# The last turn of a recommendation tower by halves of 128 samples, its last transfers on three queues, and layer 3 in four column groups

**Profile.** How to read it: one execution, slowest core, us unless ns; L and a number is a source line. 1 busy time by engine, 2 the same in 40 slices (tenths; PEclk the granted TensorE clock), 3 DMA queues, 4 the chain that set the end, 5 groups by cost and what they waited for, 6 DMA issues and landing times.

```text
span 383.4 us, 14123 instructions
## 1 busy us (share of the span) xinstructions
PE 337.1 (88%) x6176; PEld 312.0 (81%) x6176; DVE 251.8 (66%) x191; ACT 187.9 (49%) x327; POOL 252.1 (66%) x263
## 2 busy tenths in 40 slices
PE   0758758798999998999989999999999999999667
PEld 0758647798979987898979997998889997999465
DVE  2989773997439792797539792897379763963310
ACT  2466433366344743466434743475345643465322
POOL 2878877777777777777777777777777777700000
PEclk9969988899899999999999999999999999999959
DMA  6982533225233423234233433334233523210000
GB/s 245 396 243 70 166 126 104 74 81 151 62 97 101 112 89 84 80 90 144 64 90 99 117 82 103 83 93 122 68 96 90 147 58 94 75 27 9 21 13 0
DMA packets 22819, 38.96 MB, mean 102 GB/s; under 512 B 6920, under 2 KB 11664, under 8 KB 22800
## 3 DMA queue, kind: packets, MB, share of 16 engines
q1 hardware_dynamic: 14316, 21.24, 17.3%
q0 software_dynamic: 8192, 16.79, 16.6%
q10 hardware_dynamic: 292, 0.67, 0.5%
HBM read 35.52 MB, written 0.01 MB: 93 GB/s over the span
## 4 chain that ended last, share of the span: by engine, by line
PE 79%; issue 6%; DVE 5%; DMA 4%; ACT 2%; SPq 2%; ACTq 1%
PE psT L285 18%; PE psT L286 17%; PE psG L318 15%; PE psM L346 7%; PE psM L334 5%; PE psM L335 4%; PE psM L339 4%; DMA ids<-lookup_ids 4%; PE psT L299 4%; PE psG L299 3%; DVE onehot L428 3%; PE psM L354 2%; DVE table_low L453 1%; SPq L169 1%; ACT gsb L546 1%
## 5 line engine op out<-in xcount | busy, mean ns | idle before, releaser
L267 POOL DMA_INDIRECT rows<-tbl,idx x256 | 251.3, 982 | 83.9 <-issue 76.5
L428 DVE TENSOR_TENSOR onehot<-psI,row_number 128x2048 fp32r<-128x2048 f32 x80 | 178.6, 2282 | 36.2 <-ACT psI L509 22.1
L285 PE MATMUL psT<-onehot,table_high 128*128 128x256 f32 x640 | 162.7, 293 | 20.8 <-DVE table_low L453 12.3
L286 PE MATMUL psT<-onehot,table_low 128*128 128x256 f32 x640 | 159.7, 289 | 0.0
L285 PEld LDWEIGHTS psT<-onehot,table_high 128*128 128x128 f32 x640 | 126.7, 198 | 24.8 <-issue 18.1
L286 PEld LDWEIGHTS psT<-onehot,table_low 128*128 128x128 f32 x640 | 126.9, 198 | 0.0
L527 ACT ACTIVATE vecT<-psT 128x256 f32<-128x256 f32 x80 | 55.6, 698 | 67.3 <-PE psT L286 64.9
L318 PE MATMUL psG<-vecT 128*27 128x27 f32 x4096 | 59.3, 195 | 15.8 <-issue 8.4
L409 DVE COPY gsb<-psG 27x432 f32<-27x432 f32 x64 | 38.8, 606 | 51.0 <-PE psG L318 45.5
L318 PEld LDWEIGHTS psG<-vecT 128*27 128x27 f32 x4096 | 48.3, 105 | 28.8 <-issue 25.4
L546 ACT ACTIVATE gsb<-psG 27x432 f32<-27x432 f32 x64 | 33.3, 521 | 54.7 <-PE psG L318 49.4
(11 more groups left out here) (28 smaller groups left out, 171.1 us busy)
## 6 DMA issues: line engine op xcount, KB each, us to landing
ids<-lookup_ids SPq DMA_DIRECT2D x40, 256.0 KB, 3.9
rows<-tbl,idx POOLq DMA_INDIRECT x256
stage<-tbl SPq DMA_DIRECT2D x7, 512.0 KB, 11.0
stage<-w_terms SPq DMA_DIRECT2D x5, 256.0 KB, 2.7
gsb<-tbl SPq DMA_DIRECT2D x2, 512.0 KB, 7.5
terms<-dense_t SPq DMA_DIRECT2D x8, 128.0 KB, 2.5
terms<-gsb SPq DMA_DIRECT2D x15, 39.0 KB
terms<-gsb SPq DMA_DIRECT2D x15, 36.0 KB
```

Source lines behind the costliest of these rows:

```text
L267: pool.indirect_dma_start(out=rows[b][:, s, :], out_offset=None, in_=table, in_offset=bass.IndirectOffsetOnAxis(ap=idx[:, 2 * turn + b, s: ...
L285: pe.matmul(o, table_high[u][:, k, :], hot, start=k == 0, stop=False)
L286: last = pe.matmul(o, table_low[u][:, k, :], hot, start=False, stop=k == BLOCKS - 1)
L428: dve.tensor_tensor(onehot[u % HOTS][:, :, :], psI[n][:, u % 2, :].unsqueeze(1).to_broadcast([P, BLOCKS, SPAN]), row_number[:, :].unsqueez ...
```

**Timings so far.**

| what | value |
|---|---|
| time, median of 3 (lowest to highest) | 384.8 us (384.4 to 385.14) |
| the profiled execution, its time and its span | 385.19 us, 383.4 us |
| PE (TensorE) busy | 337.1 us, 88% |
| DVE (VectorE) busy | 251.8 us, 66% |
| ACT (ScalarE) busy | 187.9 us, 49% |
| POOL (GpSimd) busy | 252.1 us, 66% |
| granted TensorE clock, 352 to 360, 360 to 370, 370 to 384 us | 1.00, 0.65, 0.87 |
| PE busy in these three stretches | 8.00, 3.17, 10.73 us |
| layer 3's first and last matmul before the tail | 111.8 and 359.4 us |

**Reference program.**

```python
e = jnp.stack([tbl_0[ids[:, 0]], ..., tbl_25[ids[:, 25]]], axis=1)      # 2048 x 26 x 128
combined = jnp.concatenate([dense[:, None, :], e], axis=1)               # 2048 x 27 x 128
interactions = jnp.einsum('bfd,bgd->bfg', combined, combined)
z = jnp.concatenate([dense, interactions[:, iu0, iu1]], axis=1)          # iu0, iu1: upper triangle
h = jnp.concatenate([z, dense], axis=1)                                  # 2048 x 607
h = jnp.maximum(h @ W_top1 + b_top1, 0.0)                                # 607 -> 512
h = jnp.maximum(h @ W_top2 + b_top2, 0.0)                                # 512 -> 256
y = h @ W_top3                                                           # 256 -> 1
```

**Patch.** Layer 3 (`layer3`) computes each quarter of the 256 samples in a column group of its own, 64 columns in each, and `y` becomes 4 rows of 64 on partitions 0, 32, 64 and 96. This holds for all turns. In the last turn the three layers' first two run by halves of 128 samples: ScalarE and VectorE make half 0's high and low terms ahead of their moves of the second gram, TensorE computes layers 1 and 2 of half 0 and then those of half 1, in two alternating banks, and layer 3 comes at the end for both. The last nine transfers go on three queues: three on GpSimd's, two on ScalarE's, four on SyncE's. ScalarE moves `y` of the turn before ahead of its two transfers and stores it behind them.

```diff
@@ -81,7 +81,7 @@
         rows = [sbuf(f"rows{b}", [P, GATHERS, D]) for b in range(2)]
         vecT = sbuf("vecT", [P, SPAN, VECTORS])
         terms = sbuf("terms", [P, 2, TERMS, P])
-        y = sbuf("y", [1, SPAN])
+        y = sbuf("y", [P, SPAN // QUADS])
         w2s = sbuf("w2s", [P, CHUNKS1, HIDDEN2])
         w3s = sbuf("w3s", [P, CHUNKS2])
         b1s = sbuf("b1s", [P, CHUNKS1])
@@ -129,7 +130,15 @@
         SPREAD = 16 * TRIPLES
-        SP_TRIPLES = 5
+        ACT_TRIPLES, POOL_TRIPLES = [4, 5], [0, 1, 2]
+        SP_TRIPLES = [t for t in range(TRIPLES) if t not in ACT_TRIPLES + POOL_TRIPLES]
+        LAST = (TURNS - 1) * STEPS
+        HALF_STEPS = CHUNKS1 + CHUNKS2
+        def last_bank(step):
+            return psM[(step + 1) % 2][:, 0:P]
         block = ctx.enter_context(nc.Block())
@@ -168,12 +177,12 @@
         def load_table(queue, n):
             queue.dma_start(item(n)[0], lookup_tables[n]).then_inc(item_in[n], 16)
-        def spread_triple(queue, b, t):
+        def spread_triple(queue, b, t, done=None):
             flat = "p j s -> p (j s)"
             queue.dma_start(terms[OFFSET[t]:OFFSET[t] + HEIGHT[t], b, 0:COLS, :].rearrange(flat),
                             gsb[ROWS * b:ROWS * b + HEIGHT[t], COLS * t:COLS * (t + 1), :].rearrange(flat))\
-                 .then_inc(spread_in[b], 16)
+                 .then_inc(spread_in[b] if done is None else done, 16)
         @block.sync
         def _(sp):
@@ -269,6 +278,11 @@
                             in_offset=bass.IndirectOffsetOnAxis(ap=idx[:, 2 * turn + b, s:s + 1], axis=0),
                         ).then_inc(gathered[b][k], 16)
+            pool.wait_ge(scalar_gram, 2 * TURNS)
+            pool.wait_ge(vector_gram, 2 * TURNS)
+            for t in POOL_TRIPLES:
+                spread_triple(pool, 1, t, pool_spread_in)
         @block.tensor
         def _(pe):
             def look_up(turn, u, first=False):
@@ -348,11 +362,14 @@
                 if chunks[-1] == CHUNKS1 - 1:
                     last.then_inc(mlp_ready, 1)
-            def layer3(m):
+            def layer3(m, moved=None):
+                n = SPAN // QUADS
                 for k in range(CHUNKS2):
-                    pe.wait_ge(mlp_moved, m * STEPS + CHUNKS1 + k + 1)
-                    last = pe.matmul(psM[0][0:1, 0:SPAN], w3s[:, k:k + 1], h2[:, k, :],
-                                     start=k == 0, stop=k == CHUNKS2 - 1)
+                    pe.wait_ge(mlp_moved, m * STEPS + CHUNKS1 + k + 1 if moved is None else moved)
+                    for q in range(QUADS):
+                        last = pe.matmul(psM[0][ROWS * q:ROWS * q + 1, 0:n], w3s[:, k:k + 1],
+                                         h2[:, k, q * n:(q + 1) * n], start=k == 0, stop=k == CHUNKS2 - 1)
                 last.then_inc(mlp_ready, 1)
             pe.wait_ge(ident_ready, 1)
@@ -395,13 +412,47 @@
                 gram(1)
                 layer3(turn - 1)
             last_turn = TURNS - 1
-            for c in range(CHUNKS1):
-                layer1(last_turn, c)
-            pe.wait_ge(mlp_moved, last_turn * STEPS + CHUNKS1)
-            for c in range(CHUNKS2):
-                layer2(last_turn, c, range(CHUNKS1))
-            layer3(last_turn)
+            def bank_free(step):
+                if step:
+                    pe.wait_ge(mlp_moved, LAST + step - 1)
+                return last_bank(step)
+            def half_layer1(b, c):
+                if c == 0:
+                    pe.wait_ge(high_ready, last_turn * 2 + b + 1)
+                o = bank_free(b * HALF_STEPS + c)
+                w = slice(c * P, (c + 1) * P)
+                for j in range(TERMS):
+                    pe.matmul(o, w1_high[:, j, w], terms_high[:, b, j, :], start=j == 0, stop=False)
+                    pe.matmul(o, w1_low[:, j, w], terms_high[:, b, j, :], start=False, stop=False)
+                if c == 0:
+                    pe.wait_ge(low_ready, last_turn * 2 + b + 1)
+                for j in range(TERMS):
+                    last = pe.matmul(o, w1_high[:, j, w], terms_low[:, b, j, :], start=False, stop=j == TERMS - 1)
+                last.then_inc(mlp_ready, 1)
+            def half_layer2(b, c):
+                step = b * HALF_STEPS + CHUNKS1 + c
+                o = bank_free(step)
+                for k in range(CHUNKS1):
+                    if c == 0 and k == CHUNKS1 - 1:
+                        pe.wait_ge(mlp_moved, LAST + step)
+                    last = pe.matmul(o, w2s[:, k, c * P:(c + 1) * P], h1[:, k, b * P:(b + 1) * P],
+                                     start=k == 0, stop=k == CHUNKS1 - 1)
+                last.then_inc(mlp_ready, 1)
+            for b in range(2):
+                for c in range(CHUNKS1):
+                    half_layer1(b, c)
+                for c in range(CHUNKS2):
+                    half_layer2(b, c)
+            layer3(last_turn, LAST + 2 * HALF_STEPS)
         def move_gram(move, b, h, q):
@@ -487,12 +538,13 @@
                 gram(turn, 0)
                 for k in V_PACKS[1]:
                     pack(turn, 1, k)
+                if not more:
+                    low_terms(turn, 0)
                 gram(turn, 1)
             with dve.Fori(1, TURNS - 1) as turn:
                 one_turn(turn, True)
             one_turn(TURNS - 1, False)
-            low_terms(TURNS - 1, 0)
             low_terms(TURNS - 1, 1)
         @block.scalar
@@ -546,8 +598,12 @@
                         last = move_gram(lambda to, of: act.activation(to, of, ACT.Copy), b, h, q)
                 last.then_inc(scalar_gram, 1)
-            def high_terms(m, b):
-                act.wait_ge(spread_in[b], m * SPREAD + SPREAD)
+            def high_terms(m, b, last=False):
+                if last:
+                    act.wait_ge(spread_in[b], m * SPREAD + SPREAD - 16 * len(POOL_TRIPLES))
+                    act.wait_ge(pool_spread_in, 16 * len(POOL_TRIPLES))
+                else:
+                    act.wait_ge(spread_in[b], m * SPREAD + SPREAD)
                 act.activation(terms_high[:, b, :, :], terms[:, b, :, :], ACT.Copy).then_inc(high_ready, 1)
             def relu1(m, c):
@@ -560,13 +616,16 @@
                 act.activation(h2[:, c, :], psM[c % 2][:, 0:SPAN], ACT.Relu, bias=b2s[:, c:c + 1])\
                    .then_inc(mlp_moved, 1)
-            def store_y(m):
-                act.wait_ge(mlp_ready, m * STEPS + STEPS)
+            def move_y(m, steps=0):
+                act.wait_ge(mlp_ready, m * STEPS + STEPS + steps)
                 act.wait_ge(y_stored, m * 16 + 16)
-                act.activation(y[:, :], psM[0][0:1, 0:SPAN], ACT.Copy).then_inc(mlp_moved, 1)
-                act.wait_ge(mlp_moved, m * STEPS + STEPS)
-                act.dma_start(out[:, bass.ds(m * SPAN, SPAN)], y[:, :]).then_inc(y_stored, 16)
+                act.activation(y[:, :], psM[0][:, 0:SPAN // QUADS], ACT.Copy).then_inc(mlp_moved, 1)
+            def store_y(m, steps=0):
+                act.wait_ge(mlp_moved, m * STEPS + STEPS + steps)
+                act.dma_start(out[bass.ds(m * QUADS, QUADS), :], y[0:P:ROWS, :]).then_inc(y_stored, 16)
             act.sem_inc(y_stored, 16)
             load_table(act, 1)
@@ -634,24 +693,41 @@
                     spread_ids(turn + 1, 2)
                 relu2(turn - 1, 0)
                 relu2(turn - 1, 1)
+                if not more:
+                    high_terms(turn, 0)
                 gram(turn, 1)
+                move_y(turn - 1)
+                if not more:
+                    act.wait_ge(scalar_gram, turn * 2 + 2)
+                    act.wait_ge(vector_gram, turn * 2 + 2)
+                    for t in ACT_TRIPLES:
+                        spread_triple(act, 1, t)
                 store_y(turn - 1)
-                if not more:
-                    act.wait_ge(vector_gram, turn * 2 + 2)
-                    for t in range(SP_TRIPLES, TRIPLES):
-                        spread_triple(act, 1, t)
             with act.Fori(1, TURNS - 1) as turn:
                 one_turn(turn, True)
             one_turn(TURNS - 1, False)
             last_turn = TURNS - 1
-            high_terms(last_turn, 0)
-            high_terms(last_turn, 1)
+            def half_relu(b, layer, c):
+                step = b * HALF_STEPS + (layer - 1) * CHUNKS1 + c
+                h, bias = (h1, b1s) if layer == 1 else (h2, b2s)
+                act.wait_ge(mlp_ready, LAST + step + 1)
+                act.activation(h[:, c, b * P:(b + 1) * P], last_bank(step), ACT.Relu, bias=bias[:, c:c + 1])\
+                   .then_inc(mlp_moved, 1)
             for c in range(CHUNKS1):
-                relu1(last_turn, c)
+                half_relu(0, 1, c)
+            high_terms(last_turn, 1, True)
             for c in range(CHUNKS2):
-                relu2(last_turn, c)
-            store_y(last_turn)
+                half_relu(0, 2, c)
+            for c in range(CHUNKS1):
+                half_relu(1, 1, c)
+            for c in range(CHUNKS2):
```

(12 more changed lines are left out.)

**After the run.** Slower: a run takes 3.4% more time than it did.

| | before | with the change |
|---|---|---|
| time, median (lowest to highest) | 384.6 us (383.75 to 385.14), 4 runs | 402.45 us (396.19 to 406.3), 4 runs |
| ratio, 95% interval | | 1.034 (1.028 to 1.041) |
| span of the profiled execution | 383.4 us | 401.9 us |
| packets of program code (queue q8) | 12 | 22 |

The kernel is slower, and its executions now differ by 10 us where they differed by 1.4. The ratio counts only the two quickest of them, the medians are over all.

What follows compares the result with a forecast made beforehand. The prediction took TensorE to bound both places that the change touches. From 384.8 us it took 4.2 for layer 3 and 4.1 for the tail, giving 376.5, raised to 377.0 for unseen waits; range 373.0 to 382.5.

Steps and rivals of the forecast that it cites:

- Layer 3 takes 0.2 to 0.3 us in place of 0.87, 0.6 us less in each turn, 4.2 us in seven.: Layer 3 in all seven turns: sixteen 64-column instructions take 0.2 to 0.3 us; saves 4.2 us on a saturated TensorE.
- The half 0 layers fill the wait of 6.8 us, TensorE loses 1.4 us to ScalarE's transfers.: Tail: half 0's layers fill TensorE's 6.8 us wait; ScalarE's transfers delay relus, costing about 1.4 us before half 0's third chunk.
- A 128-column fp32r matmul costs as much as one of 256, 0.12 us.: Tail, layer 1: halving columns makes a matmul no cheaper, 0.12 us, as a 128-column weight load needs about 0.11.
- It holds no low clock; the tail is 4.1 us shorter.: Tail, from last gram to end: no low clock included, so the end comes at 379.3 us, 4.1 us less.
- Half a microsecond for waits that I can't see.: Whole kernel: 376.5 raised to 377 us for unseen waits, a late GpSimd transfer or a stretch of low clock.
- The strongest way to slower: Tail: layer-1 matmuls cost 0.21 us each, tail grows 5 us or more, end at 386; slower overall given 0.09.

**Why the prediction was wrong.**

**The main cause of 402.45 us in place of 384.6: the change's layer 3 puts 24 more instructions into the loop of TensorE's program, and so pushes the loop's end over the end of a block of 256 instructions. The loop then lies in eight such blocks in place of seven, and at some of its jumps back the program is loaded anew.** One such reload is nine packets of code, waits of 5.1, 2.3 and 2.2 us, and a stretch of low clock behind the longest (0.66 granted between 330 and 340 us); with what follows it costs 9 to 14 us, mostly 13. Of the rest of the 18 us, 3.8 lie ahead of the second start of layer 3: TensorE waits 1.62 us inside the first one, behind its sixth matmul, where the eighth block begins (a packet has started at 112.5 us); the others aren't explained. Shown by four runs: the kernel before, moved on by 24 instructions and otherwise untouched, took 413.2 us; layer 3's four groups alone 409.5 us; the whole change moved on by 232 instructions 387.3 us beside 385.65; and the whole change with only the loop's layer 3 put back 385.86 beside 385.92. The loop lies in eight blocks in the first two and in seven in the others. Where blocks end is read from the waits for code: those of the first pass stand ahead of instructions 711, 967, 1223 and 1479 in the change moved on by 112 (5.08, 1.37, 2.11 and 2.73 us) and of 711 and 2247 in the kernel before (3.93 and 1.40 us); the one inside the changed kernel's layer 3 (1.62 us) comes ahead of 3017, within two of the next step of 256 behind 2759. By this grid the kernel before's branch, instruction 3014, is the last or last but one of its block.

How the reload comes about is not shown. What the traces show is its number and its time. Nine packets start between 326.9 and 374.8 us in the changed kernel, one more than the loop has blocks; which blocks they bring stands in no trace. The first of the nine comes 0.3 to 1.1 us behind the loop's branch in all six reloads: 326.9 us behind a branch at 326.1 in the changed kernel; 202.0 and 298.3 behind 201.4 and 297.8 with layer 3's four groups alone; 157.9, 254.2 and 350.2 behind 156.8, 253.9 and 349.8 in the kernel before moved on by 24 instructions. The jump back alone does not force a load: the kernel before jumps back over seven blocks five times between 115 and 345 us, and q8 brings nothing there. Two things stay open: all three kernels that reload have their branch at instruction 3038, some 22 behind the begin of a block, so that the number of blocks isn't told apart from that place; and no run tells why only some jumps trip.

The prediction's steps:

- *Layer 3 takes 0.2 to 0.3 us in place of 0.87, 0.6 us less in each turn, 4.2 us in seven.* Right in direction, mis-sized. Sixteen instructions take 0.40 us, about 25 ns each, where the gram's took 9, and 0.2 us of issue often follow. Without reloads the next lookup starts 0.61 us after the start of layer 3 (328.00 to 328.61) where it was 0.96 (280.06 to 281.02): 0.35 us a turn, at most 2.5 us in all, of which the times of the runs without reloads show nothing.
- *The half 0 layers fill the wait of 6.8 us, TensorE loses 1.4 us to ScalarE's transfers.* The wait is gone, and 1.36 us were lost so with the loop's layer 3 put back, as forecast. In the whole change moved on by 232 instructions it was 2.10 us, since layer 3 ended earlier and ScalarE did not.
- *A 128-column fp32r matmul costs as much as one of 256, 0.12 us.* Right: 0.11 us (four in 0.61 us, the last lasting 0.28).
- *It holds no low clock; the tail is 4.1 us shorter.* **Failed.** Filling the wait with pieces did not keep the clock up. In the run with the loop's layer 3 put back it fell at 367.2 us, after the 1.36 us wait, and half 0's last chunk and layer 2 ran at 0.21 us a piece: half 1's layer 1 began 12.8 us behind layer 3's start, not 9.6. The tail took 23.6 us in place of 24.0, and 25.2 in the whole change moved on by 232 instructions. The low clock is not removed by the change: it lay on some 28 matmuls of the tail before and on some 32 with the loop's layer 3 put back.
- *Half a microsecond for waits that I can't see.* **Failed, and this is the larger part, 15 to 17 us, of the miss of 25** (402.45 us against 387.33 and 385.86 in the two runs that keep the change and have its loop in seven blocks). The sum took the rest of the loop as unchanged, and the loop now reaches into an eighth block of code. The strongest way to slower that was named, short matmuls at 0.21 us by their form or by a low clock, was put at 386 us. Its low clock came, in a part of the tail, but it isn't what made 402 us: the two runs without reloads have it too.

**What to carry to other kernels.**

Here 24 instructions more, in a loop of 1,581 or ahead of it, cost 3 to 7% (402.45, 409.53 and 413.24 us) for reasons that have nothing to do with their work: after any change to a loop's body, or to the code ahead of it, count the packets of the instruction queue and look for idle "issue" time at the jump back. The body of 1,605 instructions lay in eight blocks of 256 when it began at instruction 1434, and in seven when it began at 1546 or 1666. If the packets have grown, move the loop by dummy instructions ahead of it before judging the change; and judge a placement by the first pass too, as there TensorE waited 2.11 and 2.73 us at ends of blocks inside a gram of the change moved on by 112 instructions. Take the blocks' ends from the waits in the trace and not from the compiled program's first instruction. Cutting work into halves to fill a wait gained nothing here: a layer-1 matmul of 128 columns took 0.11 us where one of 256 took 0.12, and 1 us behind what was left of the wait, 1.36 us, the granted clock fell all the same (0.73 and 0.59 in the two stretches of 5 us from 365).

**What the runs showed of the hardware that was not expected.**

- TensorE's program was loaded in packets of 16.4 KB; a loop of 1,581 or 1,605 instructions that lay in seven blocks of 256 stayed without loads for turns on end (five kernels, 12 to 14 packets in all), and one in eight was loaded anew, nine packets and 9 to 14 us, at 1 to 3 of six jumps (three kernels, 22 to 39 packets).
- The ends of the loaded blocks stood 256 instructions apart but not at multiples of 256 of the compiled program: the waits of a first pass came ahead of its instructions 711, 967, 1223 and 1479 (5.08, 1.37, 2.11 and 2.73 us).
- The same 256 gram matmuls took 4.77 us while GpSimd gathered and 2.36 us in the last turn, when it was done; no run here tells why. PE's row in the kernel before, in turn 5:

```profile
275.44 4.77 PE L318 MATMUL psG<-vecT 128*27 128x27 f32 x256
```

- In the changed kernel the issue of three plain transfers took GpSimd 1.57 us together, and that of two took ScalarE 2.05 us.
